# A feature-crossing tower on one core: batch chunks of equal size against a short first and a short last chunk

## The chip, the cores and the metric

The kernel runs on one core of a Trainium2 chip. A core has five engines with queues of their own: PE (the matrix engine TensorE; its weight loads are listed apart as PEld), DVE (VectorE), ACT (ScalarE), POOL (GpSimd) and SP (SyncE). They meet only at semaphores. PE reads the on-chip memory SBUF and writes the accumulators in PSUM; ACT and DVE read PSUM and write SBUF; POOL cannot read PSUM and here does nothing but issue gathers. Transfers are issued by SP, ACT and POOL and share 16 DMA engines. The metric is the device time of one execution in microseconds (us), lower is better.

## What is computed

A batch of 512 samples. Each has 39 categorical ids, each id picks a 16-wide row from its own table, so a sample is a 39 x 16 block `x0`. Two crossing layers follow, and a small MLP:

```
z0   = x0[i,d] * x0[j,d]           for all pairs i,j of the 39      (d = 1..16)
cur0 = relu(z0 contracted over the pairs with W0)                   128 values per d
h, direct0 = cur0[:64], cur0[64:]
z1   = x0[i,d] * h[j,d]            39 x 64 products
cur1 = relu(z1 contracted with W1)                                  128 values per d
z    = sum over d of [direct0, cur1]                                192 per sample
y    = relu(relu([z, dense] @ W_top1 + b1) @ W_top2 + b2) @ W_top3  one number per sample
```

All of it is in 32-bit floats.

## The kernel before

One column of a matrix operand is one pair (sample, d). The batch is cut into `CH` = 16 chunks of `SB` = 32 samples, so a chunk has 32 x 16 = 512 columns (`NC`), one PSUM bank.

**Units.** The contractions go by units. DVE multiplies two stretches of 512 columns for one unit into one of four buffers `prod` (`RING` = 4, L507 for the second layer, L488, L494 and L496 for the first), and PE contracts it by two matmuls (L296, L284). A 32-bit matmul shows as two records in the trace. The first layer of a chunk has 4 units (`U0`) and 7 matmuls, so 14 records; the second has 10 units (`U1`) and 20 matmuls, 40 records. DVE can be at most four units ahead of PE.

**Order.** PE and DVE follow an order that is written out in loops over chunks `c` and units `k`: the first layer of chunk `c + 1` stands inside the second layer of chunk `c`, in front of its unit `L0_AT` = 3. In between ACT turns the first layer's result into `h_direct` (L415) and issues four transfers that spread `h` over the partitions (L427), 256 KB each. `take_cur1` (L434) evacuates the second layer.

**Where x comes from.** POOL issues one indirect DMA (L238) for each group of rows of the table: with 39 ids to a sample, three samples fit in 128 partitions, so a chunk takes 11 gathers (or 10 and two samples in the leftover partitions). The first four chunks (`PICKED`) are brought into place by PE itself: `pick(c)` multiplies the gathered rows by 0/1 matrices (L342, five positions by three matmuls, 30 records), and ACT copies the five results into `x` (L453). From chunk 4 on, SP stores the gathered rows in DRAM (`x_pair`, L215, L220), and POOL loads a pair of chunks with five indirect DMAs, one for each position (`load_pair`, L248, 512 KB each). POOL's queue is strictly in order: the gathers of chunks 0 to 5, four of chunk 6 (`AHEAD`), then `load_pair(2)` for chunks 4 and 5, and so on. `load_pair(m)` waits until both chunks are stored and until the buffer of the pair before the last is read.

**The start.** PE runs 18 matmuls on zeros (`WARM_UP`), then `pick(0)`, the first layer of chunk 0, four matmuls that spread its `h` (L357), `pick(1)`, and the loop. In the loop `pick(2)` and `pick(3)` stand in front of chunks 1 and 2.

**The end.** The MLP for the first 480 samples (L307, L317, L326) is mixed into the last chunk's second layer at units 4, 6, 8; for the last 32 samples (`LATE` = 480) it follows the last chunk: relu, the sum over d (L520), three small layers, each with a hop to ACT and back.

Of the kernel before, what the change touches and what calls it, by code (L numbers as in the profile page):

```python
# [19 lines left out]
SB = NC // D  # L20
CH = B // SB

# [3 lines left out]
GATHERS = 10  # L27
PICKED = 4
PICK_GATHERS = 11
IDS = PICKED * PICK_GATHERS + (CH - PICKED) * GATHERS  # L30
TAIL_P = PARTS * F
TAIL_F = 4
TAIL_ROWS = GATHERS
# [30 lines left out]
L0_AT = 3  # L64
AHEAD = 4
ES = 3
WARM_UP = 18
RING = 4
XS = 2
PC = 2 * NC  # L70
# [3 lines left out]
LATE = B - SB  # L74
# [4 lines left out]
def tower(nc, ids, table_starts, x_index, x_row, h_row, row_key, dense_t, table, w0a, w0b, w1, wt1, b1, wt2, b2, wt3, out):  # L79
    with ExitStack() as ctx:  # L80
# [6 lines left out]
        def sem(name):  # L87
# [23 lines left out]
        e = sb("e", [P, ES, PICK_GATHERS * D])  # L111
        x_pair = [None, None] + [nc.dram_tensor(f"x_pair{m}", [FR, PC], F32, kind="Internal").ap()
                           for m in range(2, CH // 2)]
        x = sb("x", [P, XS, POS, PC])
# [56 lines left out]
        def unit0(c, k):  # L171
            return k if c == 0 else U0 + (c - 1) * (U0 + U1) + L0_AT + k

        def unit1(c, k):
            return U0 + c * (U0 + U1) + k + (U0 if k >= L0_AT and c + 1 < CH else 0)

        def x_at(c):
            m, first = c // 2, c % 2 * NC
            return x[:, m % XS, :, first:first + NC]

        def ids_at(c):
            return c * PICK_GATHERS if c < PICKED else PICKED + c * GATHERS

        def gathered_of(c):
            return 16 * sum(PICK_GATHERS if n < PICKED else GATHERS for n in range(c % ES, c + 1, ES))

        def stored_of(c):
            return X_STORED * len([n for n in range(c % ES, c + 1, ES) if n >= PICKED])  # L190
# [7 lines left out]
        X_STORED = 16 * (PARTS + 2)  # L198
# [4 lines left out]
        def _(sp):  # L203
# [6 lines left out]
            for c in range(PICKED, CH):  # L210
                sp.wait_ge(gathered[c % ES], gathered_of(c))
                rows = x_pair[c // 2][:, c % 2 * NC:(c % 2 + 1) * NC]
                for r in range(PARTS):
                    first = r * GATHERS * D
                    sp.dma_start(rows[0:F, first:first + GATHERS * D],  # L215
                                 e[r * F:(r + 1) * F, c % ES, 0:GATHERS * D]).then_inc(x_stored[c % ES], 16)
                for n in range(2):
                    first = (PARTS * GATHERS + n) * D
# [10 lines left out]
        def _(pool):  # L229
            def gather(c, first, end):  # L230
# [5 lines left out]
                for k in range(first, end):  # L236
                    at_k = ids_at(c) + k
# [5 lines left out]
            def load_pair(m):  # L243
                for c in (2 * m, 2 * m + 1):
                    pool.wait_ge(x_stored[c % ES], stored_of(c))
                pool.wait_ge(prod_ready, unit1(2 * (m - XS) + 1, U1 - 1) + 1)
                for a in range(POS):
                    pool.indirect_dma_start(  # L248
                        out=x[:, m % XS, a, :], out_offset=None, in_=x_pair[m][0:F, :],
# [4 lines left out]
            for n, cols in enumerate((slice(0, PICK_GATHERS), slice(PICK_GATHERS, IDS))):  # L254
# [12 lines left out]
            for m in range(2, CH // 2):  # L267
                load_pair(m)
                for c in (2 * m + 2, 2 * m + 3):
                    if c < CH:  # L270
                        gather(c, AHEAD if c % 2 == 0 else 0, GATHERS)
# [4 lines left out]
        def _(pe):  # L276
            def contract0(c, k):
# [4 lines left out]
                for n in range(2 if k < U0 - 1 else 1):  # L282
                    t = 2 * k + n
                    ins = nc.tensor.matmul(acc0[c % 2][:, :], w0_sum[:, t, :],  # L284
                                           prod[:, u % RING, n, :],
# [3 lines left out]
            def contract1(c, k):  # L289
# [4 lines left out]
                for n in range(2):  # L294
                    t = 2 * k + n
                    ins = nc.tensor.matmul(acc1[c % 2][:, :], w1_sb[:, t, :], prod[:, u % RING, n, :],  # L296
# [33 lines left out]
            def pick(c):  # L330
                pe.wait_ge(gathered[c % ES], gathered_of(c))
                for a in range(POS):
# [6 lines left out]
                    for r in range(PARTS):  # L339
                        first = r * PICK_GATHERS * D  # L340
                        width = min(PICK_GATHERS * D, NC - first)
# [14 lines left out]
            for b in range(HB):  # L356
                nc.tensor.matmul(h0_ps[b][:, :], pick_h[:, b, :], h_direct[:, 0, :],  # L357
                                 start=True, stop=True).then_inc(h0_mm, 1)
# [33 lines left out]
        def _(act):  # L392
# [13 lines left out]
            def take_h(c):  # L406
# [18 lines left out]
                for b in range(HB):  # L425
                    rows = h_direct[b * P // V:(b + 1) * P // V, c % 2, :]
                    act.dma_start(h[:, c % 2, b, :], rows.unsqueeze(1).broadcast_to([P // V, V, NC])  # L427
                                  ).then_inc(h_in[c % 2][b // 2], 16)

            def take_cur1(c):  # L430
# [3 lines left out]
                nc.scalar.activation(cur1[:, c % 2, :], acc1[c % 2][:, :], ACT.Relu  # L434
# [37 lines left out]
        def _(dve):  # L472
# [4 lines left out]
            def product0(c, k):  # L477
# [7 lines left out]
                if k < U0 - 1:  # L485
# [3 lines left out]
                        prod[:, u % RING, :, :],  # L489
                        x_at(c)[:, own, :].unsqueeze(1).broadcast_to([P, 2, NC]), others,  # L490
                        ALU.mult).then_inc(prod_ready, 1)
                else:
                    rest = x_at(c)[:, REST, :]
                    nc.vector.tensor_tensor(prod[0:HALF, u % RING, 0, :], rest[0:HALF, :],  # L494
                                            rest[0:HALF, :], ALU.mult)
                    nc.vector.tensor_tensor(prod[HALF:P, u % RING, 0, :], x_at(c)[HALF:P, 0, :],  # L496
                                            rest[HALF:P, :], ALU.mult).then_inc(prod_ready, 1)

            def product1(c, k):
# [3 lines left out]
                elif a == 0:  # L503
# [4 lines left out]
                    prod[:, u % RING, :, :],  # L508
                    x_at(c)[:, a, :].unsqueeze(1).broadcast_to([P, 2, NC]),
                    h[:, c % 2, 2 * q:2 * q + 2, :], ALU.mult).then_inc(prod_ready, 1)  # L510

            def sum_direct(c):
                dve.wait_ge(h_ready, c + 1)
                nc.vector.tensor_reduce(zin_a[NF1:P, c * SB:(c + 1) * SB],  # L514
                                        h_direct[NF1:P, c % 2, :].rearrange("p (b d) -> p b d", d=D),
                                        AX_X, ALU.add).then_inc(direct_summed, 1)

            def sum_cur1(c):
                dve.wait_ge(cur1_ready, c + 1)
                nc.vector.tensor_reduce(zin_b[:, c * SB:(c + 1) * SB],  # L520
                                        cur1[:, c % 2, :].rearrange("p (b d) -> p b d", d=D),
# [16 lines left out]
            for c in range(CH):  # L538
                for k in range(U1):
                    if k == L0_AT and c + 1 < CH:  # L540
# [46 lines left out]
def by_gather(a):  # L587

    a = a.reshape(CH, SB, F)
    picked = np.zeros((P, PICKED, PICK_GATHERS), a.dtype)  # L590
    for r in range(PARTS):
        samples = a[:PICKED, r * PICK_GATHERS:(r + 1) * PICK_GATHERS]
        picked[r * F:(r + 1) * F, :, :samples.shape[1]] = samples.transpose(2, 0, 1)
    out = np.zeros((P, CH, GATHERS), a.dtype)
    for r in range(PARTS):
        out[r * F:(r + 1) * F] = a[:, r * GATHERS:(r + 1) * GATHERS].transpose(2, 0, 1)
    for n in range(2):
        last = np.zeros((CH, FR), a.dtype)
# [56 lines left out]
```

## Time and profile before

| | |
|---|---|
| median of 3 runs | 437.0 us (436.89 and 437.00; a third run took 1631.86) |
| profiled execution | 437.16 us, span in the trace 435.3 us |
| PE busy | 429.9 us, 99% of the span |
| DVE busy | 298.5 us, 69% |
| POOL busy | 245.7 us, 56%, all of it in the first 330 us |
| ACT busy | 40.9 us, 9% |
| moved by DMA | 37.95 MB, mean 87 GB/s |

The span is the time between the first and the last instruction of the profiled execution; the execution's own time is 1.86 us longer than it. A busy share does not say what bounds a stage: for that the chain of waits and the timeline of the stage are read.

### The profile page before, as it was taken

The page shows a single profiled execution, that of the slowest core. Times are in us where ns is not written, and L with a number is a line of the kernel's source. Part 1 is how long each engine was busy: PE and PEld are TensorE (multiplying, and loading weights), DVE is VectorE, ACT ScalarE, POOL GpSimd, SP SyncE. Part 2 cuts the span into 40 slices and gives each one's busy share as a digit, 9 for nine tenths or more (in the row PEclk, how much of TensorE's full clock was granted, in tenths as well). Part 3 has the DMA queues.
Part 4 walks back from the last instruction along what each step waited for, and adds up shares of the span by engine and source line. Part 5 has one row for each costly group of instructions (what it writes and reads, how often), then busy time and mean ns, then how long its engine had stood idle before and what let it go on. Part 6 is the DMA issues. An engine that isn't in the chain of part 4 may idle for free.

```text
span 435.3 us, 3090 instructions
## 1 busy us (share of the span) xinstructions
PE 429.9 (99%) x1100; PEld 201.0 (46%) x1100; DVE 298.5 (69%) x280; ACT 40.9 (9%) x71; POOL 245.7 (56%) x200
## 2 busy tenths in 40 slices
PE   8989999999999999999999999999999999999997
PEld 3556455464444444444444444444444444444444
DVE  1246765758788778787887878787787787778210
ACT  1024012030000000000000000000000000000212
POOL 5787887888888878858885888488622000000000
PEclk9999999999999999999999999999999999999999
DMA  8400140412815381548235631666075505041000
GB/s 244 131 6 7 14 93 8 89 26 60 263 43 104 110 239 14 97 125 203 38 55 144 185 81 19 144 193 109 7 141 203 96 0 92 5 79 19 1 0 0
DMA packets 23841, 37.95 MB, mean 87 GB/s; under 512 B 6645, under 2 KB 11441, under 8 KB 23698
## 3 DMA queue, kind: packets, MB, share of 16 engines
q10 hardware_dynamic: 10320, 17.72, 20.1%
q0 software_dynamic: 9568, 17.08, 14.8%
q1 hardware_dynamic: 3938, 2.95, 2.4%
q8 instruction: 8, 0.13, 0.1%
q14 instruction: 7, 0.06, 0.0%
HBM read 21.05 MB, written 0.96 MB: 51 GB/s over the span
## 4 chain that ended last, share of the span: by engine, by line
PE 91%; POOL 5%; issue 2%; DMA 1%; ACT 0%; DVE 0%
PE acc L296 63%; PE acc L284 21%; POOL e L238 5%; PE h_ps L342 3%; PE acc L317 2%; PE h_ps L307 2%; DMA starts_sb<-table_starts 1%; DMA e<-table,rows_sb 1%; PE acc L326 0%; PE acc L342 0%; POOL rows_sb L255 0%; DVE zin_b L520 0%; ACT cur L434 0%; ACT h_sb L445 0%; ACT y_sb L448 0%
## 5 line engine op out<-in xcount | busy, mean ns | idle before, releaser
L296 PE MATMUL acc<-prod,w_sb 128*128 128x512 f32 x640 | 278.2, 592 | 0.0
L507 DVE TENSOR_TENSOR prod<-x,h 128x1024 f32<-128x1024 f32 x160 | 194.4, 1224 | 61.0 <-PE acc L296 28.9
L238 POOL DMA_INDIRECT e<-table,rows_sb x164 | 207.1, 1263 | 49.9 <-issue 48.8
L296 PEld LDWEIGHTS acc<-prod,w_sb 128*128 128x128 f32 x640 | 121.4, 190 | 151.9 <-issue 151.9
L284 PE MATMUL acc<-prod,w_sum 128*128 128x512 f32 x224 | 98.8, 592 | 0.4 <-DVE prod L488 0.4
L488 DVE TENSOR_TENSOR prod<-x 128x1024 f32<-128x1024 f32 x48 | 58.6, 1226 | 38.6 <-PE acc L296 18.8
L284 PEld LDWEIGHTS acc<-prod,w_sum 128*128 128x128 f32 x224 | 42.5, 190 | 53.7 <-issue 53.7
L248 POOL DMA_INDIRECT x<-x_pair,index_sb x30 | 37.6, 1252 | 30.5 <-DVE prod L507 14.4
L434 ACT ACTIVATE cur<-acc 128x512 f32<-128x512 f32 x16 | 9.6, 597 | 172.6 <-PE acc L296 172.6
L415 ACT ACTIVATE h_direct<-acc 128x512 f32<-128x512 f32 x16 | 9.6, 597 | 164.5 <-PE acc L284 164.5
L520 DVE TENSOR_REDUCE zin_b<-cur 128x32 f32<-128x512 f32 x16 | 10.9, 680 | 14.6 <-ACT cur L434 14.6
L348 PE MATMUL acc<-zeros 128*128 128x512 f32 x36 | 18.8, 688 | 1.5 <-DVE zeros L524 1.5
L494 DVE TENSOR_TENSOR prod<-x 64x512 f32<-64x512 f32 x16 | 10.9, 682 | 7.5 <-PE acc L296 7.4
L342 PEld LDWEIGHTS h_ps<-e,pick_x 128*128 128x128 f32 x102 | 15.1, 190 | 1.4 <-issue 1.4
L342 PE MATMUL h_ps<-e,pick_x 128*128 128x176 f32 (+1 forms) x102 | 15.4, 308 | 0.0
L348 PEld LDWEIGHTS acc<-zeros 128*128 128x128 f32 x36 | 7.9, 222 | 11.5 <-issue 10.1
L453 ACT ACTIVATE x<-h_ps 128x512 f32<-128x512 f32 x17 | 10.2, 597 | 16.8 <-PE h_ps L342 16.8
L514 DVE TENSOR_REDUCE zin_a<-h_direct 64x32 f32<-64x512 f32 x16 | 10.9, 683 | 0.5
L496 DVE TENSOR_TENSOR prod<-x 64x512 f32<-64x512 f32 x16 | 11.0, 690 | 0.2
L317 PE MATMUL acc<-h_sb,wt_sb 128*128 128x480 f32 (+1 forms) x32 | 8.6, 421 | 0.0
L529 DVE TENSOR_SCALAR pick_x<-x_row_sb,key_sb 128x640 f32<-128x640 f32 x3 | 1.5, 565 | 8.0 <-DMA h_row_sb<-h_row 8.0
L317 PEld LDWEIGHTS acc<-h_sb,wt_sb 128*128 128x128 f32 x32 | 4.9, 191 | 3.5 <-issue 3.5
(26 smaller groups left out, 43.1 us busy)
## 6 DMA issues: line engine op xcount, KB each, us to landing
h<-h_direct ACTq DMA_DIRECT2D x60, 256.0 KB, 5.9
e<-table,rows_sb POOLq DMA_INDIRECT x164, 3.3
w_sb<-w SPq DMA_DIRECT2D x1, 1280.0 KB, 11.7
x_pair<-e SPq DMA_DIRECT2D x36, 24.4 KB
wt_sb<-wt ACTq DMA_DIRECT2D x1, 512.0 KB, 10.2
x<-x_pair,index_sb POOLq DMA_INDIRECT x30, 5.9
w_ij<-w0a ACTq DMA_DIRECT2D x1, 448.0 KB, 4.0
w_ji<-w0b ACTq DMA_DIRECT2D x1, 448.0 KB, 7.4
```

The source lines that it names most:

```text
L238: pool.indirect_dma_start(out=e[:, c % ES, k * D:(k + 1) * D], out_offset=None, in_=table, in_offset=bass.IndirectOffsetOnAxis(ap=rows_sb[ ...
L248: pool.indirect_dma_start(out=x[:, m % XS, a, :], out_offset=None, in_=x_pair[m][0:F, :], in_offset=bass.IndirectOffsetOnAxis(ap=index_sb[ ...
L284: ins = nc.tensor.matmul(acc0[c % 2][:, :], w0_sum[:, t, :], prod[:, u % RING, n, :], start=(t == 0), stop=(t == TILES0 - 1))
L296: ins = nc.tensor.matmul(acc1[c % 2][:, :], w1_sb[:, t, :], prod[:, u % RING, n, :], start=(t == 0), stop=(t == TILES1 - 1))
L317: ins = nc.tensor.matmul(h2_ps[m][:, lo:hi], wt2_sb[:, k, m * P:(m + 1) * P], h1_sb[:, k, lo:hi], start=(k == 0), stop=(k == M1 - 1))
L342: ins = nc.tensor.matmul(x_ps[c][a][:, first:first + width], pick_x[:, r, a, :], e[:, c % ES, 0:width], start=True, stop=True)
L348: nc.tensor.matmul(warm_ps[:, :], zeros[:, 0:P], zeros[:, :], start=True, stop=True)
L488: nc.vector.tensor_tensor(prod[:, u % RING, :, :], x_at(c)[:, own, :].unsqueeze(1).broadcast_to([P, 2, NC]), others, ALU.mult).then_inc(pr ...
L494: nc.vector.tensor_tensor(prod[0:HALF, u % RING, 0, :], rest[0:HALF, :], rest[0:HALF, :], ALU.mult)
L496: nc.vector.tensor_tensor(prod[HALF:P, u % RING, 0, :], x_at(c)[HALF:P, 0, :], rest[HALF:P, :], ALU.mult).then_inc(prod_ready, 1)
L507: nc.vector.tensor_tensor(prod[:, u % RING, :, :], x_at(c)[:, a, :].unsqueeze(1).broadcast_to([P, 2, NC]), h[:, c % 2, 2 * q:2 * q + 2, :] ...
L514: nc.vector.tensor_reduce(zin_a[NF1:P, c * SB:(c + 1) * SB], h_direct[NF1:P, c % 2, :].rearrange("p (b d) -> p b d", d=D), AX_X, ALU.add). ...
```

## The change

The chunks get sizes of their own: 18 samples, fifteen times 32, and 14, together again 512, in 17 chunks. Widths, offsets, gather counts and the MLP's split follow from the sizes. The first chunk takes 6 gathers where it took 11; the last takes 5 and no store of leftover samples; the total of ids columns stays 164. The warm-up has 11 matmuls for 18. The place of the next chunk's first layer becomes a list: in front of unit 5 in chunk 0, in front of unit 0 in chunk 1 (so chunk 2's first layer stands in front of all of chunk 1's second), in front of unit 3 elsewhere. `pick(1)` and `pick(2)` move to that place, each followed by a wait until ACT has copied all five positions; `pick(3)` stays in front of chunk 2. The last 14 samples are what the MLP does at the end.

```diff
+SIZES = [18] + [32] * 15 + [14]
+CH = len(SIZES)
+FIRST = [sum(SIZES[:c]) for c in range(CH)]
+WIDTHS = [D * size for size in SIZES]
...
-GATHERS = 10
 PICKED = 4
-PICK_GATHERS = 11
+GATHERS = [6, 11, 11, 11] + [10] * 12 + [5]
...
-L0_AT = 3
+L0_AT = [5, 0] + [3] * (CH - 3)
 AHEAD = 4
-WARM_UP = 18
+WARM_UP = 11
-LATE = B - SB
+LATE = FIRST[CH - 1]
...
-            for n, cols in enumerate((slice(0, PICK_GATHERS), slice(PICK_GATHERS, IDS))):
+            for n, cols in enumerate((slice(0, GATHERS[0]), slice(GATHERS[0], IDS))):
...
-                    gather(0, 0, PICK_GATHERS)
-            gather(1, 0, PICK_GATHERS)
-            gather(2, 0, PICK_GATHERS)
-            gather(3, 0, PICK_GATHERS)
-            gather(4, 0, GATHERS)
+                    gather(0, 0, GATHERS[0])
+            for c in range(1, PICKED + 2):
+                gather(c, 0, GATHERS[c])
+            gather(PICKED + 2, 0, AHEAD)
             pool.wait_ge(index_in, 16)
-            gather(5, 0, GATHERS)
-            gather(6, 0, AHEAD)
...
-            pick(1)
             pe.wait_ge(w1_in, 16)
             for c in range(CH):
-                if 2 <= c + 1 < PICKED:
-                    pick(c + 1)
+                if c == 2:
+                    pick(3)
                 for k in range(U1):
-                    if k == L0_AT and c == 0:
-                        pe.wait_ge(x_ready[1], POS)
-                    if k == L0_AT and c + 1 < CH:
+                    if c + 1 < CH and k == L0_AT[c]:
+                        if c < 2:
+                            pick(c + 1)
+                            pe.wait_ge(x_ready[c + 1], POS)
                         for k0 in range(U0):
                             contract0(c + 1, k0)
                     contract1(c, k)
...
-            take_x(1)
             for c in range(CH):
                 if c + 1 < CH:
+                    if c + 1 < PICKED:
+                        take_x(c + 1)
                     take_h(c + 1)
-                    if 2 <= c + 2 < PICKED:
-                        take_cur1(c)
-                        take_x(c + 2)
-                        continue
```

On PE, from the matmuls that spread chunk 0's `h` (`pick_h`) to the end of chunk 1's first layer (`w_sum`; `w_sb` is the second layer's weight, `acc_0` and `acc_1` are the accumulators of even and odd chunks), there stood before:

```order
L357 MATMUL h_ps<-h_direct,pick_h 128x512 x4
L342 MATMUL acc_1<-e,pick_x 128x176 x2
...
L342 MATMUL h_ps<-e,pick_x 128x160
L296 MATMUL acc_0<-prod,w_sb 128x512 x6
L284 MATMUL acc_1<-prod,w_sum 128x512 x7
```

And now:

```order
L359 MATMUL h_ps<-h_direct,pick_h 128x288 x4
L297 MATMUL acc_0<-prod,w_sb 128x288 x10
L344 MATMUL acc_1<-e,pick_x 128x176 x2
...
L344 MATMUL h_ps<-e,pick_x 128x160
L285 MATMUL acc_1<-prod,w_sum 128x512 x7
L297 MATMUL acc_0<-prod,w_sb 128x288 x10
```

Five units of chunk 0's second layer now stand in front of `pick(1)`, which stood in front of all of them. The new place of chunk 2's first layer, behind `pick(2)` and in front of chunk 1's second layer:

```order
L344 MATMUL h_ps<-e,pick_x 128x160
L285 MATMUL acc_0<-prod,w_sum 128x512 x7
L297 MATMUL acc_1<-prod,w_sb 128x512 x20
```

Chunk 1's second layer is in one piece of 20 matmuls; before, 6 of them stood in front of chunk 2's first layer.

On POOL, from the first addition of ids to the first load of a pair, before:

```order
L255 TENSOR_TENSOR rows_sb<-ids_sb,starts_sb 128x11
L238 DMA e<-table,rows_sb 128x16 x11
L255 TENSOR_TENSOR rows_sb<-ids_sb,starts_sb 128x153
L238 DMA e<-table,rows_sb 128x16 x57
L248 DMA x<-x_pair,index_sb 128x1024 x5
```

And now:

```order
L259 TENSOR_TENSOR rows_sb<-ids_sb,starts_sb 128x6
L240 DMA e<-table,rows_sb 128x16 x6
L259 TENSOR_TENSOR rows_sb<-ids_sb,starts_sb 128x158
L240 DMA e<-table,rows_sb 128x16 x57
L251 DMA x<-x_pair,index_sb 128x1024 x5
```

The first load of a pair has 63 gathers in front of it where it had 68.

## Rows read from the trace of the kernel before

**Rows 1.** The page: busy time with share, and slices of the span.

```profile
PE 429.9 (99%) x1100; PEld 201.0 (46%) x1100; DVE 298.5 (69%) x280; ACT 40.9 (9%) x71; POOL 245.7 (56%) x200
...
PEclk9999999999999999999999999999999999999999
```

**Rows 2.** The chain that ended last: start, us, what.

```profile
33.26 2.50 DMA e<-table,rows_sb
...
63.59 4.34 PE h_ps L342 x30
...
106.60 17.17 PE acc L296 x40
123.77 6.01 PE acc L284 x14
...
415.18 6.44 PE acc L317 x16
...
428.70 0.60 ACT cur L434
```

**Rows 3.** Timeline of PE: start, us, what, count [idle before it].

```profile
1.46 18.78 PE L348 MATMUL acc<-zeros 128*128 128x512 f32 x36 [1.46 <-DVE zeros L524]
20.07 3.64 PE L342 MATMUL h_ps<-e,pick_x 128*128 128x176 f32 x24
24.98 6.25 PE L284 MATMUL acc<-prod,w_sum 128*128 128x512 f32 x14 [0.41 <-DVE prod L488]
32.01 3.67 PE L357 MATMUL h_ps<-h_direct,pick_h 128*128 128x512 f32 x8 [0.78 <-ACT h_direct L415]
```

**Rows 4.** Timeline of the weight loads in the warm-up.

```profile
7.60 0.22 PEld L348 LDWEIGHTS acc<-zeros 128*128 128x128 f32 x1 [0.52 <-issue]
8.06 0.19 PEld L348 LDWEIGHTS acc<-zeros 128*128 128x128 f32 x1 [0.24 <-issue]
8.48 0.19 PEld L348 LDWEIGHTS acc<-zeros 128*128 128x128 f32 x1 [0.24 <-issue]
```

**Rows 5.** Timeline of ACT and DVE around chunk 0's `h` and chunk 1's `x`.

```profile
33.21 0.60 ACT L421 ACTIVATE h<-h_ps 128x512 f32<-128x512 f32 x1 [1.34 <-PE h_ps L357]
40.45 0.60 ACT L453 ACTIVATE x<-h_ps 128x512 f32<-128x512 f32 x1 [0.27 <-PE h_ps L342]
```

**Rows 6.** Timeline of POOL: gathers and loads.

```profile
30.77 0.94 POOL L238 DMA_INDIRECT e<-table,rows_sb  x1 [0.30 <-issue]
...
86.62 1.89 POOL L238 DMA_INDIRECT e<-table,rows_sb  x1 [0.30 <-issue]
...
104.70 1.42 POOL L248 DMA_INDIRECT x<-x_pair,index_sb  x1 [0.30 <-issue]
...
108.20 0.93 POOL L248 DMA_INDIRECT x<-x_pair,index_sb  x1 [0.30 <-issue]
...
145.90 1.41 POOL L248 DMA_INDIRECT x<-x_pair,index_sb  x1 [0.30 <-issue]
```

**Rows 7.** The loads of `x` (L248), windows 104:113 and 145:155: time from issue to landing.

```profile
DMA to landing us min/median/max: 4.5/10.9/12.0
DMA to landing us min/median/max: 4.4/5.9/6.8
```

**Rows 8.** ACT's four transfers of `h`, and DVE's first product of chunk 4.

```profile
107.27 5.53 ACTq L427 DMA_DIRECT2D h<-h_direct  x4
119.32 1.23 DVE L488 TENSOR_TENSOR prod<-x 128x1024 f32<-128x1024 f32 x1 [0.90 <-DMA x<-x_pair,index_sb]
```

**Rows 9.** Groups by line and shape: busy us, mean ns, idle before.

```profile
L507 DVE TENSOR_TENSOR prod<-x,h 128x1024 f32<-128x1024 f32 x160 | 194.4, 1224 | 61.0 <-PE acc L296 28.9 <-PE acc L284 13.1 <-DMA h<-h_direct 9.9
L434 ACT ACTIVATE cur<-acc 128x512 f32<-128x512 f32 x16 | 9.6, 597 | 172.6 <-PE acc L296 172.6
L520 DVE TENSOR_REDUCE zin_b<-cur 128x32 f32<-128x512 f32 x16 | 10.9, 680 | 14.6 <-ACT cur L434 14.6
```

**Rows 10.** Timeline of PE behind the last chunk.

```profile
430.99 1.95 PE L317 MATMUL acc<-h_sb,wt_sb 128*128 128x32 f32 x16
```

More of the change, by code:

```diff
@@ L19 @@
 NC = 512
-SB = NC // D
-CH = B // SB
+SIZES = [18] + [32] * 15 + [14]
+CH = len(SIZES)
+FIRST = [sum(SIZES[:c]) for c in range(CH)]
+WIDTHS = [D * size for size in SIZES]
 PARTS = 3
-GATHERS = 10
 PICKED = 4
-PICK_GATHERS = 11
-IDS = PICKED * PICK_GATHERS + (CH - PICKED) * GATHERS
+GATHERS = [6, 11, 11, 11] + [10] * 12 + [5]
+IDS = sum(GATHERS)
+IDS_AT = [sum(GATHERS[:c]) for c in range(CH)]
 TAIL_P = PARTS * F
 TAIL_F = 4
-TAIL_ROWS = GATHERS
+TAIL_ROWS = 10
 TAIL_END = TAIL_P + TAIL_ROWS
@@ L109, in tower @@
         b2_sb = sb("b2_sb", [P, M2])
[L111 to L114, printed above, removed]
+        e = sb("e", [P, ES, max(GATHERS) * D])
+        x_pair = [nc.dram_tensor(f"x_pair{m}", [FR, sum(WIDTHS[2 * m:2 * m + 2])], F32, kind="Internal").ap()
+                  if 2 * m >= PICKED else None for m in range((CH + 1) // 2)]
+        x = sb("x", [P, XS, POS, 2 * NC])
         h_direct = sb("h_direct", [P, 2, NC])
@@ L211, in _ @@
                 sp.wait_ge(gathered[c % ES], gathered_of(c))
-                rows = x_pair[c // 2][:, c % 2 * NC:(c % 2 + 1) * NC]
+                rows = x_pair[c // 2][:, pair_at(c):pair_at(c) + WIDTHS[c]]
                 for r in range(PARTS):
[L214 to L218, printed above, removed]
+                    first = r * GATHERS[c] * D
+                    width = min(GATHERS[c] * D, WIDTHS[c] - first)
+                    sp.dma_start(rows[0:F, first:first + width],
+                                 e[r * F:(r + 1) * F, c % ES, 0:width]).then_inc(x_stored[c % ES], 16)
+                for n in range(2 if has_tail(c) else 0):
+                    first = (PARTS * GATHERS[c] + n) * D
                     at = n * TAIL_F * D
@@ L243, in load_pair @@
             def load_pair(m):
-                for c in (2 * m, 2 * m + 1):
+                chunks = range(2 * m, min(2 * m + 2, CH))
+                for c in chunks:
                     pool.wait_ge(x_stored[c % ES], stored_of(c))
@@ L248, in load_pair @@
                     pool.indirect_dma_start(
-                        out=x[:, m % XS, a, :], out_offset=None, in_=x_pair[m][0:F, :],
+                        out=x[:, m % XS, a, 0:sum(WIDTHS[c] for c in chunks)], out_offset=None,
+                        in_=x_pair[m][0:F, :],
                         in_offset=bass.IndirectOffsetOnAxis(ap=index_sb[:, a:a + 1], axis=0),
@@ L270, in _ @@
                     if c < CH:
-                        gather(c, AHEAD if c % 2 == 0 else 0, GATHERS)
+                        gather(c, AHEAD if c % 2 == 0 else 0, GATHERS[c])
                 if 2 * m + 4 < CH:
@@ L587, in by_gather @@
 def by_gather(a):
[L589 to L598, printed above, removed]
-        last[:, :F] = a[:, PARTS * GATHERS + n]
-        out[TAIL_P:TAIL_END, :, n * TAIL_F:(n + 1) * TAIL_F] = (
-            last.reshape(CH, TAIL_ROWS, TAIL_F).transpose(1, 0, 2))
-    return np.concatenate([picked.reshape(P, -1), out[:, PICKED:].reshape(P, -1)], 1)
+    columns = []
+    for c in range(CH):
+        size, gathers = SIZES[c], GATHERS[c]
+        of_chunk = a[FIRST[c]:FIRST[c] + size]
+        out = np.zeros((P, gathers), a.dtype)
+        for r in range(PARTS):
+            samples = of_chunk[r * gathers:(r + 1) * gathers]
+            out[r * F:(r + 1) * F, :len(samples)] = samples.T
+        for n, sample in enumerate(of_chunk[PARTS * gathers:]):
+            last = np.zeros(FR, a.dtype)
+            last[:F] = sample
+            out[TAIL_P:TAIL_END, n * TAIL_F:(n + 1) * TAIL_F] = last.reshape(TAIL_ROWS, TAIL_F)
+        columns.append(out)
+    return np.concatenate(columns, 1)
 def row_keys():
```

75 lines of the change are left out of this document (39 added, 36 removed).

## The prediction

> **What bounds the kernel now.** I read the shares first: PE is busy for 99% of the span at a full granted clock, DVE for 69%, POOL for 56% [rows 1]. So the question is when PE's unbroken stream begins and how much is in it. The chain of waits answers the first: it runs back through POOL's gathers to the landing of chunk 1's last one at 35.76 [rows 2]. From there PE never waits until the last chunk's relu at 428.70, and a tail of 6.6 us follows (435.3 - 428.7). The timeline shows the start as PE sees it: warm-up until 20.07, `pick(0)`, first layer at 24.98, the spreading of `h` at 32.01, and no idle time over 1 us [rows 3]. One other place has little room. DVE waited for the load of `x` before chunk 4's first product at 119.32 [rows 8], and PE began that layer at 123.77 [rows 2]; a product takes 1.23 us, so PE had 3.2 us left.
>
> **Unit prices.** A full record is 17.17 / 40 = 0.429 us [rows 2]. A pick record (176, 176, 160 columns) is 4.34 / 30 = 0.145 [rows 2]. So a record's time goes with its columns down to 160 at least, and 288 columns cost 0.242, 224 columns 0.188. At 32 columns 16 records take 1.95 us, 0.122 each [rows 10]. For the new 96-column picks the two bounds are 0.080 (by columns) and 0.145 (the nearest row); I take 0.12, the shortest spacing shown.
>
> **The start, as PE reaches it.**
> - Seven matmuls of warm-up less are 14 records. In [rows 4] the loads stand 0.43 apart from 8.06 on and twice as far before, so the ones removed are fast ones: 20.07 - 14 x 0.43 = 14.05.
> - `pick(0)`: 30 x 0.12 = 3.6, to 17.7. Chunk 0's first layer, 14 x 0.242 = 3.4 plus a hop of 0.2, to 21.3; relu and hop 0.6; spreading `h` 8 x 0.242 = 1.95, to 23.9. Before, the second copy of `h` ended 2.6 us behind the start of the spreading [rows 3, 5]; with 288 columns that is nearer 1.7, and a product of 0.7 follows: second layer at 24.5.
> - Five units of it, 20 x 0.242 = 4.85, to 29.35. Here `pick(1)` needs 17 gathers. A gather is 1.25 us from start to start where DVE is quiet (0.94 + 0.30, [rows 6]). Six from 3.84 end at 11.2, the addition puts the next at 12.0, ten steps more at 24.5; DVE's work beside them adds about 2 us, and 2.5 us is the landing [rows 2]: 29.0. So no wait, or one under 1 us.
> - `pick(1)` is 4.34, and now PE waits for ACT's fifth copy, which starts 0.25 behind the last record and lasts 0.60 [rows 5]: 0.9 us of new idle time. Before, 12 records of other work hid it. First layer of chunk 1, 6.01; the other five units, 4.85: 45.45.
> - `pick(2)`, 4.34, the same new 0.9, first layer 6.01, the whole second layer 17.17: 73.9. Its gathers start 11 times 1.25 to 1.6 us behind those of chunk 1, so they land between 43 and 47: a wait of 0 to 1.9.
> - `pick(3)` 4.34, 12 records 5.15, first layer of chunk 3 6.01, 28 records 12.02: 101.4. Then 12 records, 5.15. PE stands before chunk 4's first layer at **106.5**, 17.3 us earlier than before.
>
> **The same place, as POOL reaches it.** POOL was never idle up to the first load of a pair at 104.70 [rows 6]: 68 gathers and 0.8 us for the addition in 100.9 us, 1.47 each. The change takes five gathers out of this queue and nothing else. At 1.25 to 1.47 each that is 6.2 to 7.4 us, so the load starts at 97.3 to 98.5; I take 98.0. PE gained 17.3 us there and POOL 6.7, and the room was 3.2: something must be left over. The third of the five loads starts 3.0 to 3.5 behind the first [rows 6]; I take 3.3. Its landing took 10.9 (median) in that pair, where ACT's four transfers of `h` ran at the same time [rows 7, 8], and 5.9 in the next, where the first three loads ran without them. Now chunk 3's first layer ends at 89.4 and its `h` is issued until 96, before the loads, so I take 5.9. A product and its hops are 1.4. Chunk 4's first layer can start at 98.0 + 3.3 + 5.9 + 1.4 = **108.6**. PE waits 2.1 us for it, and every wait of the start named above lies inside those 2.1 us.
>
> How POOL is slowed deserves a word. With DVE quiet a gather takes 0.94, beside its products up to 1.89 [rows 6], and the mean is 0.22 us above the quiet price. 
>
> **From chunk 4 on.** Before, 435.3 - 123.77 = 311.5 us followed. The change adds to it the last chunk, 54 records x 0.188 = 10.2; 36 MLP records of 498 columns in place of 480 (6.44 / 16 = 0.4025 each at 480, [rows 2]), 0.5; and takes from the tail 0.24 of a relu and 0.30 of a sum, which have 224 elements in place of 512 (597 and 680 ns in [rows 9], at about 0.83 and 1.04 ns an element), 0.6 with the smaller hops. DVE's product of 448 elements is about 0.63 us against a unit's 0.75 on PE, so it keeps up; ACT's copies between the MLP's layers (0.9 us behind PE) have two units, 1.5 us, to hide under. Together 321.7. The next pairs have room: POOL needs 41.2 us from one to the next (104.70 to 145.90, [rows 6]), PE 46.4. The picks and spreading of chunk 0 cost less too, but ahead of the wait, where it counts for nothing.
>
> **The sum.** 108.6 + 321.7 = 430.3 for the span, 5.0 less than 435.3. The execution's time is 1.86 longer than its span, 432.1; the median of the runs shown lies 0.16 under the profiled one. I say 432.0.
>
> **The rivals.**
> - *PE sets the pace* (0.25). If the loads land earlier than PE, by a landing of 4.4 [rows 7] and a start at 97.3, layer 0 of chunk 4 starts at 106.5: span 428.2, time 429.9. For it: the waits are short and the bounds reach it. Against it: the middle of every bound is on POOL's side.
> - *The start is later* (0.12). Chunk 0's last gather or chunk 1's land late, as the ids, weights and gathers share the DMA in the first 15 us, and `pick(2)` waits the full 1.9. PE arrives at 110 to 112: 433.3 to 435.3.
> - *The loads meet the transfers of `h`, and PE cools* (0.06). If PE is some 6 us late with chunk 3's first layer, ACT issues at 96 to 102, the landing is 10.9 as before, and chunk 4 starts at 98.0 + 3.3 + 10.9 + 1.4 = 113.6. From 113.5 on the change gains nothing: 435.3 + 1.7 = 437.0. A pause of 7 us may also bring the half clock back; the warm-up ran its first 6.6 us at half pace [rows 4], worth 3.3, and so 440.3, slower than before. No pause before was over 1 us, so no row shows at which the clock falls. The Trainium skill, page "TensorE: Matmul & The Clock Gate", section "Why this matters for your kernels", warns of such idle stretches between bursts; no row here bears it out.
> - *A narrow record is not cheaper* (0.02). If a record costs 0.429 whatever its columns, the last chunk adds 54 x 0.241 = 13 us: 445. It decides only if the pick records at 0.145 are no guide.
> - *More is gained* (0.05). A start 3 us earlier than I reckon and gathers that suffer less, under 428.3.
>
> **Numbers.** My forecast has 0.50, with 430.5 to 434 as its own range. The range that should hold 8 in 10 takes in PE's pace below and most of the late start above: 429.3 to 435.5. Two per cent of 437.0 is 8.7 us, about what a measurement of this kernel tells from no change: faster means under 428.3, slower over 445.7. Faster: the last rival and a little of the first, 0.07. Slower: the narrow record and a worse form of the collision, 0.03. Within: 0.90.
>
> **What would show it.** Warm-up over at 14, pick(1) near 29, two idle times of 0.9 behind `pick(1)` and `pick(2)`; the first load at 98 with no idle time of POOL before it; a wait of PE for DVE's product, and of that for the load of `x`, before chunk 4's first layer, which starts near 108.6; then no wait to the end, records of 0.19 in the last chunk, a tail of 6.0. It is wrong if PE waits at another pair too, if the landing is over 8, or if the narrow picks or last chunk cost by the record.

## The result, and the profile after

The changed kernel takes 434.86 us (434.25 to 435.03, 5 runs) against 437.0 before: ratio 0.9945, 95% interval 0.9931 to 0.9960. That is 2.1 us gained where I forecast 5.0. The sign and the range (429.3 to 435.5) held; the size did not. The time is that of the rival "the start is later" (433.3 to 435.3), to which I gave 0.12. The profiled execution took 435.03, its span is 433.0. Here and below, an execution that took over 1.5% longer than the fastest of its kernel is left out of medians and ratios.

The page of the changed kernel, busy shares and slices (answering to [rows 1]):

```profile
PE 423.7 (98%) x1140; PEld 209.7 (48%) x1140; DVE 299.8 (69%) x297; ACT 39.4 (9%) x73; POOL 249.9 (58%) x205
...
PEclk9699999999999999999999999999999999999999
DMA  8400524019153915381347315660675052312000
```

One digit of the clock is new: the granted clock of the second slice, 10.8 to 21.7 us, is 0.6. PE's timeline there (start, us, what, idle before), answering to [rows 3]:

```profile
1.46 11.25 PE L350 MATMUL acc<-zeros 128*128 128x512 f32 x22 [1.46 <-DVE zeros L526]
16.14 5.41 PE L344 MATMUL h_ps<-e,pick_x 128*128 128x96 f32 x24 [3.43 <-DMA e<-table,rows_sb]
21.34 1.00 PE L344 MATMUL acc<-e,pick_x 128*128 128x96 f32 x6
22.17 3.59 PE L285 MATMUL acc<-prod,w_sum 128*128 128x288 f32 x14
26.35 2.18 PE L359 MATMUL h_ps<-h_direct,pick_h 128*128 128x288 f32 x8 [0.59 <-ACT h_direct L417]
28.94 5.09 PE L297 MATMUL acc<-prod,w_sb 128*128 128x288 f32 x20 [0.41 <-DVE prod L509]
33.87 1.90 PE L344 MATMUL acc<-e,pick_x 128*128 128x176 f32 x12
...
39.06 6.28 PE L285 MATMUL acc<-prod,w_sum 128*128 128x512 f32 x14 [0.69 <-ACT x L457]
...
55.22 6.28 PE L285 MATMUL acc<-prod,w_sum 128*128 128x512 f32 x14 [0.69 <-ACT x L457]
```

The warm-up is over at 12.7, then PE waits 3.43 us for a gather. The 30 pick records take 6.2 us (16.14 to 22.34), 0.21 each. From there each step is as long as forecast. Stages of 2 us show the pause and what ran meanwhile. Behind the stage and its length stand the busy times of PE, PEld, DVE, ACT and POOL, then the granted clock, the DMA share and GB/s:

```profile
12.00:14.00 2.00, 0.71 (x2) 0.00 (x0) 1.58 (x3) 0.00 (x0) 1.60 (x2) 1.00 1.00 346
14.00:16.00 2.00, 0.00 (x0) 0.00 (x0) 0.00 (x0) 0.00 (x0) 1.39 (x3) 0.71 0.75 176
16.00:18.00 2.00, 1.86 (x9) 1.89 (x10) 0.00 (x0) 0.26 (x1) 1.70 (x2) 0.50 0.07 8
18.00:20.00 2.00, 2.00 (x11) 2.00 (x11) 0.00 (x0) 0.56 (x2) 1.39 (x3) 0.50 0.04 4
20.00:22.00 2.00, 2.00 (x13) 2.00 (x13) 0.76 (x1) 0.82 (x2) 1.70 (x2) 0.58 0.09 8
```

The 16 DMA engines are nearly full until 15. The granted clock falls within the pause and is 0.50, the 1.2 GHz level, until the picks are nearly over. The chain that ended last (start, us, what), answering to [rows 2]:

```profile
10.20 5.80 DMA e<-table,rows_sb
16.00 0.14 issue
16.14 5.41 PE h_ps L344 x24
...
111.32 6.01 PE acc L285 x14
...
416.06 6.68 PE acc L319 x16
...
427.01 0.37 ACT cur L438
```

The last gather of chunk 0, issued at 10.20, lands after 5.80 us. The chain no longer passes through the gathers of chunk 1, and PE does not wait at chunk 4's first layer, at 111.32. The loads for that layer on POOL (the first and the third of five), the time of the third from issue to landing, and the product on DVE, answering to [rows 6, 7, 8]:

```profile
93.98 1.47 POOL L251 DMA_INDIRECT x<-x_pair,index_sb  x1 [0.30 <-issue]
...
97.00 0.95 POOL L251 DMA_INDIRECT x<-x_pair,index_sb  x1 [0.30 <-issue]
```

```profile
DMA to landing us min/median/max: 9.8/9.8/9.8
```

```profile
107.02 1.23 DVE L490 TENSOR_TENSOR prod<-x 128x1024 f32<-128x1024 f32 x1 [0.86 <-DMA x<-x_pair,index_sb]
```

The third load took 9.8 us to land; the first product ended at 108.25, and PE could have started near 108.4. It came 2.9 us later. From 111.3 to the end are 321.7 us (433.0 - 111.3), the figure of the prediction.

### The profile page after: what moved, and what is told of

The parts are those of the page before. It is cut to its first block, busy times and chain, and to the rows that moved or that the text cites. A ratio compares the mean times of both kernels' runs of the same rounds, so it can differ in the third digit from the quotient of the medians.

```text
span 433.0 us, 3214 instructions
## 1 busy us (share of the span) xinstructions
PE 423.7 (98%) x1140; PEld 209.7 (48%) x1140; DVE 299.8 (69%) x297; ACT 39.4 (9%) x73; POOL 249.9 (58%) x205
## 4 chain that ended last, share of the span: by engine, by line
PE 95%; DMA 2%; POOL 1%; ACT 1%; issue 1%; DVE 0%; ACTq 0%
PE acc L297 64%; PE acc L285 22%; PE h_ps L344 4%; PE acc L319 2%; PE h_ps L309 2%; DMA e<-table,rows_sb 1%; POOL e L240 1%; PE acc L344 1%; DMA starts_sb<-table_starts 1%; PE acc L328 0%; ACT x L457 0%; ACT h L423 0%; DVE prod L509 0%; PE h_ps L359 0%; ACT h_direct L417 0%
## 5 line engine op out<-in xcount | busy, mean ns | idle before, releaser
L297 PE MATMUL acc<-prod,w_sb 128*128 128x512 f32 (+2 forms) x680 | 278.4, 567 | 0.4 <-DVE prod L509 0.4
L509 DVE TENSOR_TENSOR prod<-x,h 128x1024 f32<-128x1024 f32 (+2 forms) x170 | 194.7, 1160 | 57.5 <-PE acc L297 29.3
L285 PE MATMUL acc<-prod,w_sum 128*128 128x512 f32 (+2 forms) x238 | 99.2, 568 | 1.4 <-ACT x L457 1.4
L490 DVE TENSOR_TENSOR prod<-x 128x1024 f32<-128x1024 f32 (+2 forms) x51 | 58.8, 1163 | 42.1 <-ACT x L457 23.3
L438 ACT ACTIVATE cur<-acc 128x512 f32<-128x512 f32 (+2 forms) x17 | 9.7, 572 | 182.4 <-PE acc L297 177.1
L417 ACT ACTIVATE h_direct<-acc 128x512 f32<-128x512 f32 (+2 forms) x17 | 9.7, 572 | 160.2 <-PE acc L285 153.9
L344 PE MATMUL h_ps<-e,pick_x 128*128 128x176 f32 (+2 forms) x102 | 17.2, 335 | 3.4 <-DMA e<-table,rows_sb 3.4
L522 DVE TENSOR_REDUCE zin_b<-cur 128x32 f32<-128x512 f32 (+2 forms) x17 | 11.0, 647 | 11.4 <-ACT cur L438 11.4
L496 DVE TENSOR_TENSOR prod<-x 64x512 f32<-64x512 f32 (+2 forms) x17 | 11.1, 650 | 7.5 <-PE acc L297 7.5
L516 DVE TENSOR_REDUCE zin_a<-h_direct 64x32 f32<-64x512 f32 (+2 forms) x17 | 11.1, 651 | 0.5
L498 DVE TENSOR_TENSOR prod<-x 64x512 f32<-64x512 f32 (+2 forms) x17 | 11.2, 658 | 0.2
```

Source lines behind the costliest of these rows:

```text
L285: ins = nc.tensor.matmul(acc0[c % 2][:, 0:WIDTHS[c]], w0_sum[:, t, :], prod[:, u % RING, n, 0:WIDTHS[c]], start=(t == 0), stop=(t == TILES ...
L297: ins = nc.tensor.matmul(acc1[c % 2][:, 0:WIDTHS[c]], w1_sb[:, t, :], prod[:, u % RING, n, 0:WIDTHS[c]], start=(t == 0), stop=(t == TILES1 ...
L344: ins = nc.tensor.matmul(x_ps[c][a][:, first:first + width], pick_x[:, r, a, :], e[:, c % ES, 0:width], start=True, stop=True)
L490: nc.vector.tensor_tensor(prod[:, u % RING, :, 0:WIDTHS[c]], x_at(c)[:, own, :].unsqueeze(1).broadcast_to([P, 2, WIDTHS[c]]), others, ALU. ...
L496: nc.vector.tensor_tensor(prod[0:HALF, u % RING, 0, 0:WIDTHS[c]], rest[0:HALF, :], rest[0:HALF, :], ALU.mult)
L498: nc.vector.tensor_tensor(prod[HALF:P, u % RING, 0, 0:WIDTHS[c]], x_at(c)[HALF:P, 0, :], rest[HALF:P, :], ALU.mult).then_inc(prod_ready, 1)
```

## The experiments

Each ratio is against the kernel before, measured beside it: 437.18 us beside e1 to e5, 437.19 beside e6 to e9, 437.26 beside e10 to e12. There is no e4. The changed kernel was not measured again beside them, so a comparison with it goes by the ratios (its own is 0.9945, 0.9931 to 0.9960).

**e1: a longer warm-up.**

```diff
-WARM_UP = 11
+WARM_UP = 15
```

> The changed kernel with 15 matmuls of warm-up in place of 11. Theory A (the start is late because chunk 0's last gather lands at 16.0, PE has nothing to do for 3.4 us before it, and the granted clock is 0.50 when pick(0) runs): the warm-up now ends near 16 (up to 17.4 if the clock rises as late as in the profile of before), the clock stays at 1.0, the 30 pick records take 3.6 to 4.3 us in place of 6.2, and the time is 1.2 to 2.6 us less than the changed kernel's 434.86: 432.3 to 433.7. Theory B (records of 96 columns cost 0.2 us by themselves, at any clock): the picks still take 6.2 us, the time is 434.9 or up to 1.3 more. Theory C (POOL's loads for chunk 4 set the pace, not the start): no change, 434.9.

433.36, ratio 0.9917 (0.9900 to 0.9933), as theory A said. PE's timeline:

```profile
1.46 15.32 PE L350 MATMUL acc<-zeros 128*128 128x512 f32 x30 [1.46 <-DVE zeros L526]
16.61 2.81 PE L344 MATMUL h_ps<-e,pick_x 128*128 128x96 f32 x24
...
109.28 6.17 PE L285 MATMUL acc<-prod,w_sum 128*128 128x512 f32 x14
```

The picks start 0.5 us later than in the changed kernel and end 2.3 earlier; 24 records show 2.81 us against 5.41. So a 96-column record is 0.11 us at the full clock (granted 1.00) and 0.21 at half: theory A. B is out. C is out for this size of gain: the layer of chunk 4 follows 1.9 earlier, and so does the end of the span (431.1 for 433.0).

**e2: the weights behind chunk 0's gathers**, on their old queues.

```diff
+            sp.wait_ge(gathered[0], gathered_of(0))
             sp.dma_start(w1_sb[:, :, :], w1).then_inc(w1_in, 16)
...
             act.wait_ge(zeroed, 3)
+            act.wait_ge(gathered[0], gathered_of(0))
             act.dma_start(wt1_a[0:DENSE, :], wt1[NF1 + L:, :]).then_inc(mlp_in, 16)
```

> The changed kernel, but SP issues the second layer's weights and ACT issues the MLP's weights only when chunk 0's gathers have landed. Theory A (the last gather takes 5.8 us to land because the weights hold the 16 DMA engines at a share of 1.0 until 15): it now lands in about 2.6 us, at 13; PE is idle for under 1 us, the clock stays at 1.0, pick(0) ends near 16.8 in place of 22.3; the time is 5 to 5.7 us less if nothing else binds, 429.2 to 429.9. Theory C (chunk 4's x is next in line): PE is before chunk 4's first layer at 105.6, the third load is issued at 97.0 and lands 5.9 to 10 later, so that layer starts between 105.6 and 108.4 and the time is 429.2 to 432.0, with an idle time of PE there if it is over 429.9. Theory D (a landing of nearly 6 us is what gathers cost in this stage anyway): no change, or worse by the later weights.

436.46, ratio 0.9984 (0.9974 to 0.9995): slower than the changed kernel. The timelines of PE and ACT:

```profile
12.88 2.89 PE L345 MATMUL h_ps<-e,pick_x 128*128 128x96 f32 x24 [0.24 <-DMA e<-table,rows_sb]
...
20.59 5.78 PE L286 MATMUL acc<-prod,w_sum 128*128 128x288 f32 x14 [4.15 <-DVE prod L492]
```

```profile
12.82 0.34 ACTq L401 DMA_DIRECT2D wt_a<-wt  x1
...
17.24 1.28 ACT L459 ACT_TABLE_LOAD   x1 [17.24 <-issue]
18.53 1.32 ACT L459 ACTIVATE x<-h_ps 128x288 f32<-128x288 f32 x4
```

The gather landed 2.4 us after its issue, PE began at 12.88, and the picks ran at the full clock: what theory A says of the landing is shown (for the weights on SP and on ACT together; they were not moved one by one), D is out. But ACT's queue now held eight transfers and the load of its table in front of the copies, until 18.5. The pause moved behind the picks, grew to 4.15 us, and the first layer ran at half clock (5.78 for 3.6). My expectation had missed what is queued behind ACT's wait.

**e3: the order of before** with the new sizes. `pick(1)` goes back ahead of `w1_in`, `pick(2)` to the head of chunk 1, and ACT's copies with them:

```diff
-L0_AT = [5, 0] + [3] * (CH - 3)
+L0_AT = [3] * (CH - 1)
...
+            pick(1)
             pe.wait_ge(w1_in, 16)
             for c in range(CH):
-                if c == 2:
-                    pick(3)
+                if 2 <= c + 1 < PICKED:
+                    pick(c + 1)
...
```

> The changed kernel's chunk sizes, gathers and warm-up with the order of before: pick(1) ahead of chunk 0's second layer, pick(2) and pick(3) in front of chunks 1 and 2, next first layer in front of unit 3 everywhere. Theory A (with so late a start the new order only adds two waits for ACT's last copy, 0.69 us each and 0.27 of a broken pipeline): pick(1) can start at 28.3, chunk 1's gathers land at 28.1, both waits go, and the time is 1.4 to 1.9 us less, 433.0 to 433.5. Rival (the order is what the change gains by): the gathers of chunk 1 or 2 make PE wait here by more than that, and the time is 435 to 437.

434.87, ratio 0.9949 (0.9933 to 0.9966): the same as the changed kernel, neither of the two expectations. PE's timeline:

```profile
49.19 4.61 PE L344 MATMUL h_ps<-e,pick_x 128*128 128x176 f32 x30 [0.70 <-DMA e<-table,rows_sb]
...
111.03 6.25 PE L285 MATMUL acc<-prod,w_sum 128*128 128x512 f32 x14 [1.40 <-DVE prod L493]
```

The two waits for ACT's last copy are gone. In their place PE waits 0.70 for chunk 2's gathers and 1.40 for chunk 4's `x`. Here a bound by the loads can be seen, as in my forecast, though later and not by POOL's queue alone: PE was there at 109.6, the loads gave way at 111.0, and POOL had itself waited 2.5 us for the store of chunk 5.

**e5: late weights, 12 of warm-up, old order together**, that is, the edits of e2 and e3.

> The late weights, 12 matmuls of warm-up, and the order of before with the new chunk sizes. If the order matters only once the start is early, PE comes to pick(1) at 22 to 23 and chunk 1's last gather lands at 28.1, as POOL's queue has not changed: an idle time of 5 us, pick(1) at half clock, and the time is that of the old order with the late start or up to 3 us over it, 433 to 436. If the new order never pays, this is the best of the four, 428 or less.

435.12, ratio 0.9951 (0.9934 to 0.9967). ACT's queue delayed the start as in e2, so PE came to `pick(1)` at 30, behind the gathers, and the number tells nothing of the order. e9 repeats the question.

**e6: the late weights all on SP.** In the changed kernel SP issues nothing between 4 and 73 us.

```diff
+            sp.wait_ge(gathered[0], gathered_of(0))
             sp.dma_start(w1_sb[:, :, :], w1).then_inc(w1_in, 16)
+            sp.wait_ge(zeroed, 3)
+            sp.dma_start(wt1_a[0:DENSE, :], wt1[NF1 + L:, :]).then_inc(mlp_in, 16)
...
-            act.wait_ge(zeroed, 3)
-            act.dma_start(wt1_a[0:DENSE, :], wt1[NF1 + L:, :]).then_inc(mlp_in, 16)
...
```

> The changed kernel; SP waits until chunk 0's gathers have landed and then issues the second layer's weights and the eight loads for the MLP, so that ACT has none of them in its queue. Theory A (what cost e2 its gain was ACT, busy with issuing until 17.2 while the picks waited for their copies): gathers land at 12.7, picks run at the full clock from 12.9 to 16.6, the first layer starts near 17 in place of 22.3, and PE reaches chunk 4's first layer at 106. Theory C (then the load of chunk 4's x binds): the third load, issued near 97, lands 8 to 10 later as in e1, e3 and e5, that layer starts at 108.5 to 109.5 with 2 to 3 us of idle time in front of it, and the time is 432 to 433, at most 1.4 under e1. Without that bound it is 429.5. If the later weights cost something else again: 434 or more.

434.24, ratio 0.9918 (0.9891 to 0.9946); the four runs lie between 433.16 and 435.15, so it is about e1, not under it, and over the 432 to 433 that I expected. The execution that was profiled is the longest of the four. PE's timeline, and three stages of it:

```profile
13.18 2.89 PE L354 MATMUL h_ps<-e,pick_x 128*128 128x96 f32 x24 [0.43 <-DMA e<-table,rows_sb]
...
16.89 3.63 PE L295 MATMUL acc<-prod,w_sum 128*128 128x288 f32 x14 [0.15 <-DVE prod L491]
...
29.31 2.00 PE L354 MATMUL acc<-e,pick_x 128*128 128x176 f32 x12 [0.52 <-DMA e<-table,rows_sb]
...
48.58 6.29 PE L354 MATMUL h_ps<-e,pick_x 128*128 128x176 f32 x30 [2.85 <-DMA e<-table,rows_sb]
...
111.50 6.17 PE L295 MATMUL acc<-prod,w_sum 128*128 128x512 f32 x14
```

```profile
46.00:48.00 2.00, 0.00 (x0) 0.00 (x0) 0.00 (x0) 0.41 (x1) 1.39 (x3) 1.00 0.85 203
48.00:50.00 2.00, 1.42 (x6) 1.42 (x7) 0.00 (x0) 0.00 (x0) 1.68 (x2) 0.76 0.77 125
50.00:52.00 2.00, 2.00 (x8) 2.00 (x8) 0.00 (x0) 0.63 (x2) 1.41 (x2) 0.50 0.21 31
```

The start is what I had forecast and better: first layer at 16.89, second at 23.70 (forecast 24.5). Then the 5.3 us are given back: 0.52 at `pick(1)`, 2.85 at `pick(2)`, where chunk 2's gathers are late, and 1.8 for half a clock behind that pause. PE comes to chunk 4 at 111.5, no earlier than in the changed kernel. Had it come over 0.4 us earlier, the load would have stopped it: its product ended at 111.1.

**e7 and e8: the first pair's load split** into five loads of 256 KB for chunk 4 and five for chunk 5, on top of e6 and of the changed kernel.

```diff
+                if m == 2:
+                    for n in range(2):
+                        for a in range(POS):
+                            pool.indirect_dma_start(
+                                out=x[:, 0, a, n * NC:(n + 1) * NC], out_offset=None,
+                                in_=x_one[n][0:F, :],
...
+                            ).then_inc((x_in5 if n else x_in[0])[a], 16)
+                    return
```

> e6, and the first pair's load split: five loads of 256 KB for chunk 4, then five for chunk 5 with semaphores of their own. Theory C (the load is bound by its volume, 2.6 MB for the pair, not by its start): chunk 4's third load lands 4 to 6 after its issue, at 101 to 103, PE does not wait, chunk 4's first layer starts at 106 and the time is 429.5, some 2.5 to 3 less than e6. If the five further issues on POOL (7 us) make chunk 6 late, an idle time appears there and the gain is gone. If the landing does not depend on the volume: as e6.

> The changed kernel with the split load alone. PE had 3 us to spare at chunk 4 in the changed kernel, as its start was late, so both theories A and C say no change, 434.9 (434.3 to 435.3); a gain of over 1 us would mean that the loads bound it after all.

e7: 437.1 (433.61 to 439.43, eight runs), ratio 0.9989 (0.9960 to 1.0018). e8: 436.08 (433.96 to 439.84), ratio 0.9981 (0.9958 to 1.0004). Both scatter widely and neither gains; I had expected 429.5 and 434.9. The third load lands 7.3 us behind its issue in e7 against 11.1 in e6, and chunk 4's product began at 106.25 against 109.88, so the split does bring it forward by 3.6 us. But five more instructions on POOL make the next pair late. PE and DVE of e8 before the first layer of chunk 6:

```profile
156.37 6.25 PE L297 MATMUL acc<-prod,w_sum 128*128 128x512 f32 x14 [1.11 <-DVE prod L504]
```

```profile
154.96 3.54 DVE L504 TENSOR_TENSOR prod<-x 128x1024 f32<-128x1024 f32 x3 [4.86 <-DMA x<-x_pair,index_sb]
```

PE waits 1.11 us there, and nowhere else behind chunk 4 until the last layers: the next bound is at chunk 6. That e8 lost about 1 us against the changed kernel was in no theory. The profiled execution is the shortest of its ten, so it does not show where the others lost more; that cause is open.

**e9: e6 with the order of before.**

> e6 with the order of before (pick(1) ahead of chunk 0's second layer, pick(2), pick(3) in front of chunks 1 and 2). With an early start PE comes to pick(1) near 22.5, and chunk 1's eleven gathers land at 28: an idle time of 5 to 5.5, after which the clock is at half for some 3 us, so that pick(1) starts 5.5 later than PE is ready and chunk 0's second layer starts where it does in the late start. If the new order is there to cover these gathers, this is slower than e6 at PE's arrival before chunk 4 (108.5 to 110 against 106), and as the load binds there, by 0 to 1.5 us in time: 432.5 to 434.5. If the order does not matter: as e6.

435.20, ratio 0.9953 (0.9936 to 0.9969): 1.0 over e6, whose interval (0.9891 to 0.9946) it just overlaps, and over the 432.5 to 434.5 that I expected.

```profile
28.69 3.78 PE L354 MATMUL acc<-e,pick_x 128*128 128x176 f32 x12 [5.24 <-DMA e<-table,rows_sb]
...
111.45 6.17 PE L295 MATMUL acc<-prod,w_sum 128*128 128x512 f32 x14
```

PE stood before `pick(1)` at 23.4 and waited 5.24 us, and 12 pick records took 3.78 for 1.90 in the changed kernel. The new order does cover this wait: it puts 4.9 us of chunk 0's second layer in front of it (0.52 left in e6). But e6 then waits for chunk 2's gathers, and both reach chunk 4 at the same moment, 111.45 and 111.50, where I had expected 108.5 to 110 against 106. So the traces do not show the order to be worth time, with the early start or without it (e3). What sets the two profiled executions apart (spans of 434.5 and 433.4) lies in the last layers. The same 16 narrow records of e9 and of e6, and a stage of e9 at that place:

```profile
429.05 3.07 PE L329 MATMUL acc<-h_sb,wt_sb 128*128 128x14 f32 x16
```

```profile
429.09 1.94 PE L329 MATMUL acc<-h_sb,wt_sb 128*128 128x14 f32 x16
```

```profile
430.00:431.00 1.00, 1.00 (x6) 1.00 (x6) 0.00 (x0) 0.00 (x0) 0.00 (x0) 0.50 0.00 0
```

In e9 the granted clock falls to 0.50 there, with no pause of PE that the timeline lists before it, and this costs 1.1 us; in e6 it is 1.00 in the same stage and falls behind 431. e5 shows the same as e9 (2.96 us for these records). A difference of about 1 us between two profiled executions can therefore come from the end and say nothing of the edit.

**e10: the warm-up of before in the changed kernel** (`WARM_UP = 18`), and **e11: the warm-up of the change in the kernel before** (`WARM_UP = 11`).

> The changed kernel with the warm-up of before, 18 matmuls. If the idle gap and the half clock at pick(0) are what the short warm-up costs, while each matmul beyond the landing at 16.0 costs its own 0.86 us: the warm-up ends between 18.5 and 20, picks run at full clock, the first layer starts 2 to 3.4 later than with 15 matmuls, and the time is 1.3 to 3 over e1: 434.7 to 436.4, so the changed kernel with 11 and with 18 matmuls are about alike, and both lose to 15. If the clock is not the cause, 18 is slower than 11 by the 2 to 3.9 us that the warm-up ends behind the landing: 437 to 438.8.

> The kernel before with 11 matmuls of warm-up. Its eleventh gather lands near 19.5, so PE is idle for 5 to 7 us and pick(0) runs at half clock, to some 26 in place of 24.5: the first layer and h follow 1.5 to 2 later. pick(1) waited for the gathers of chunk 1 until 35.76 with 0.95 us to spare, so the time is 0.5 to 1.5 over before: 437.5 to 438.5. If the start does not matter there at all: 437.0.

e10: 436.19, ratio 0.9976 (0.9958 to 0.9994), first pick at 18.68, full clock. 11, 15 and 18 matmuls give 434.86, 433.36 and 436.19: of the three, the best is the one whose warm-up ends with the landing. So against the kernel before, the change without its shorter warm-up gains 1.1 us (0.3 to 1.8), and the shorter warm-up brings the rest. e11: 439.10, ratio 1.0035 (1.0021 to 1.0049), a little more than expected:

```profile
19.75 6.07 PE L342 MATMUL h_ps<-e,pick_x 128*128 128x176 f32 x24 [5.60 <-DMA e<-table,rows_sb]
...
37.63 1.90 PE L342 MATMUL acc<-e,pick_x 128*128 128x176 f32 x12
```

A pause of 5.60 us, half clock (granted 0.50), and `pick(1)` at 37.6 for 35.8. The seven matmuls were not spare work even before.

**e12: narrow chunks at the end only**, with the warm-up and the order of before (the order's lines, as in e3, are left out here).

```diff
-SIZES = [18] + [32] * 15 + [14]
+SIZES = [32] * 15 + [18, 14]
-GATHERS = [6, 11, 11, 11] + [10] * 12 + [5]
+GATHERS = [11] * 4 + [10] * 11 + [6, 5]
-L0_AT = [5, 0] + [3] * (CH - 3)
+L0_AT = [3] * (CH - 2) + [1]
...
-WARM_UP = 11
+WARM_UP = 18
...
```

> The changed kernel with the start of before (18 matmuls, chunk 0 of 32 samples, the old order) and narrow chunks only at the end: fifteen times 32, then 18 and 14 samples; the last first layer stands in front of unit 1 of the chunk of 18, so that h has time. By my sum the narrow end is worth nothing: 54 records more at 2.5 ns of fixed time, MLP records of 498 columns for 480 (+0.5), a tail shorter by 0.6. So 437.0 (436.5 to 437.6), and all that the change gains comes from its first chunk. If the short last chunk is worth more than that, under 436.

437.15, ratio 1.0003 (0.9990 to 1.0017), span 435.1. The short last chunk is worth nothing that shows (0.7 us at most either way), as reckoned. So, as far as this resolves, the 2.1 us come from the start.

## Why the prediction was wrong, step by step

- **The step that failed is the first of the start:** "20.07 - 14 x 0.43 = 14.05", with `pick(0)` beginning there. It let the warm-up alone set the start of `pick(0)`. I reckoned a landing for chunk 1's gathers, and for chunk 0's none; and the 2.5 us that I used there came from a row at 33 us, where the DMA engines are idle. The row that bears on it was in the trace of before, the gather issued at 10.24:

```profile
DMA to landing us min/median/max: 5.5/5.5/5.5
```

  10.24 + 5.5 = 15.7, 1.7 after the forecast end of the warm-up. Measured: 16.0, and the picks at 16.14, 2.1 late. e2 shows the cause: with the weights behind it, the same gather lands in 2.4. The warm-up too ended elsewhere than reckoned, at 12.7 for 14.05, which made the pause longer but not the picks later.
- **The pause brought the half clock**, 2.6 us more: 6.2 for 3.6. I had the mechanism, but hung it on a pause of 7 us at chunk 4. Here the clock fell in a pause of 3.4 us, and in e6 in one of 2.85; in pauses of 1.77 (e8) and 2.70 (e7, before `pick(2)`) it stayed at 1.00. The page "TensorE: Matmul & The Clock Gate" of the Trainium skill, section "Why this matters for your kernels", warns of idle stretches between bursts; the trace agrees (granted clock 0.50).
- **The other steps of the start held:** 22.34 to 34.03 is 11.7 us against 11.65 (17.7 to 29.35); each new wait for ACT's fifth copy is 0.69 and 0.27 of broken pipeline, 0.96 against 0.9. PE came to chunk 4 at 111.3 against 106.5, nearly all of it the 4.7 us of the first two points.
- **POOL's bound was rightly placed by luck: two errors cancel.** The loads started at 93.98, not 98.0: POOL was slowed less, 1.42 us a gather. Why is not shown; DVE was busy for 55% of that stretch before and after alike. The landing was 9.8, not 5.9. Here ACT's transfers of `h` were issued from 94.82 on, into the loads, since PE was late; but in e3 the loads began only as the last of these was issued (98.81 and 98.86), and the third still took 8.2, so transfers issued ahead of the loads do not leave them alone either, as I had assumed with 5.9. A landing of over 8 was one of my signs of being wrong. PE could have started at 108.4 against 108.6. It did not bind, since PE was later. In e3 the loads did.
- **From chunk 4 on:** 321.7 against 321.7 (the terms as written add up to 321.6). The narrow records cost 0.19 each, the MLP's 6.68 for 6.44, the relu 0.37 for 0.60.
- **So the gain:** 108.6 became 111.3, 2.7 us, and the time is 434.86 for 432.0, the rest being the difference between span and execution (2.03 here, 1.86 before). With the start mended POOL's queue takes over at once: in e6 at `pick(1)` and `pick(2)`, with chunk 4's load ready only 0.4 us before PE, and in e8 at chunk 6. No version is shown to be better than e1, 433.36, which leaves the weights where they are and only lets the warm-up reach the landing.
- **The rival that met the time did so in part by luck.** It had the late landing, for the reason that e2 shows. But it counted on a full wait of 1.9 us at `pick(2)`, which did not come (PE starts it at 50.02 without one), and it had no half clock, which took that place with 2.6.

## What to carry to other kernels

A landing time goes with the moment more than with the transfer (5.8 and 2.4 us here for the same gather): take it from the row at the same place in the program, next to the transfers that will be under way then. When work in front of a wait is removed, ask first what the wait is for and when it arrives; the removed dummy work may have covered both a landing and the clock. And where a queue in order (POOL's here) feeds every early stage, an earlier start can be handed back at the next stage that it feeds, as in e6, so look for the second and the third bound before counting the first as won.

## What the runs showed that I had not expected

The warm-up does not take the same time in each execution. The same 22 records took 11.25 us in the changed kernel and 12.78 in e8. Their weight loads stand 0.85 us apart at first and 0.43 later, and the step came at 4.8 us in the one and at 8.1 in the other. That this is the clock rising is my reading of the pace: the granted clock is listed as 1.00 throughout. e8's warm-up and picks:

```profile
1.46 12.78 PE L362 MATMUL acc<-zeros 128*128 128x512 f32 x22 [1.46 <-DVE zeros L540]
16.00 2.89 PE L356 MATMUL h_ps<-e,pick_x 128*128 128x96 f32 x24 [1.77 <-DMA e<-table,rows_sb]
```

So in e8 the pause was only 1.8 us long, the clock stayed at 1.00, the pick records took 2.89 us, and PE came to chunk 4 at 108.74. The start of the changed kernel's own profile, with its step at 4.8, has the half clock and 111.3. The two kernels differ only in stores and loads of `x` that come after 70 us. So whether the half clock comes seems to depend on a moment that the program does not set, and a warm-up that ends short of a wait makes the time itself uneven. The runs of the changed kernel fall in two groups, 434.25 and 434.86 to 435.03. Their mean granted clocks are 0.994 to 0.995 and 0.990 to 0.992, against 0.999 in e8: the two shorter runs had less of the half clock, but not none. Only one run of the five was profiled, so where they had it is open.
